# Routing of a mixture-of-experts layer: VectorE's chain in one piece or in three

## The diff under test

The one function `places`, which VectorE runs behind step 0 of the first group, becomes three: `block_ends` behind step 0, `positions` behind step 1, `experts_of_blocks` behind step 2. `pos_ready` is now counted up by the second position cast, and not by `after`, which has moved into the third part. No instruction is added or dropped; the one wait behind `pos_ready` on VectorE itself is now a wait in its own chain.

```diff
-            def places():
+            end = ends[1][:, PADE:]
+
+            def block_ends():
 
                 ch.wait()
                 ch.link(v.tensor_scalar(cnt_i[:], counts[:, B * E:], float(P - 1), None, ALU.add))
...
                     i = 1 - i
-                end = ends[i][:, PADE:]
+                assert i == 1
                 ch.link(v.tensor_tensor(begin[:], end, blocks[:], ALU.subtract))
                 ch.link(v.tensor_scalar(begin[:], begin[:], float(P), None, ALU.mult))
+
+            def positions():
                 ch.link(v.tensor_tensor(rank[:], counts[:, 0:B * E].rearrange("p (b e) -> p b e", b=B), begin[:].unsqueeze(1).to_broadcast([P, B, E]), ALU.add))
                 for hot, pos in ((hot1, pos1), (hot2, pos2)):
                     ch.link(v.tensor_tensor(prod[:], hot[:], rank[:], ALU.mult))
                     ch.link(v.tensor_reduce(posf[:], prod[:], AX.X, ALU.add))
-                    ch.step(v.tensor_copy(pos[:], posf[:]))
-                    ch.wait()
-                v.tensor_tensor(after[:], c32[:, C_IOTAB:C_IOTAB + BLK].unsqueeze(2).to_broadcast([P, BLK, E]),
-                                end.unsqueeze(1).to_broadcast([P, BLK, E]), ALU.is_ge).then_inc(pos_ready, 1)
-
-                v.wait_ge(pos_ready, 1)
+                    if pos is pos1:
+                        ch.step(v.tensor_copy(pos[:], posf[:]))
+                    else:
+                        v.tensor_copy(pos[:], posf[:]).then_inc(pos_ready, 1)
+
+            def experts_of_blocks():
+                ch.link(v.tensor_tensor(after[:], c32[:, C_IOTAB:C_IOTAB + BLK].unsqueeze(2).to_broadcast([P, BLK, E]),
+                                end.unsqueeze(1).to_broadcast([P, BLK, E]), ALU.is_ge))
                 ch.link(v.tensor_reduce(eid[:], after[:], AX.X, ALU.add))
...
                     expert_lo(idx, n % 2)
-                    if late and i == 0 and n == 0:
-                        places()
+                    if late and i == 0 and n < 3:
+                        (block_ends, positions, experts_of_blocks)[n]()
```

## The computation

```python
def moe_forward(hidden_states, router_w, w1, w2, w_gate, w_up, w_down):
    x = hidden_states.reshape(-1, h)                      # 2048 rows of 256
    logits = x @ router_w                                 # 8 experts
    top_logits, top_indices = jax.lax.top_k(logits, TOPK) # 2 of them
    scores = jax.nn.softmax(top_logits, axis=-1)
    flat_idx = top_indices.reshape(-1)
    sorted_pos = jnp.argsort(flat_idx, stable=True)
    permuted = x[sorted_pos // TOPK]
    expert_ids = flat_idx[sorted_pos]
    ...
    for e in range(E):
        mask = (expert_ids == e)[:, None]
        f1 = permuted * mask @ w1[e]
        g, u = jnp.split(f1, 2, axis=-1)
        act = jax.nn.silu(g) * u
        out = out + jnp.where(mask, act @ w2[e], 0.0)
    unperm = jnp.zeros_like(out).at[sorted_pos].set(out)
    combined = (unperm.reshape(T, TOPK, h) * scores[..., None]).sum(axis=1)
    shared = jax.nn.silu(x @ w_gate) * (x @ w_up) @ w_down
    return (combined + shared).reshape(b, s, h)
```

## Where the time went without the edit

| | us |
|---|---|
| median of 3 runs (lowest to highest) | 798.56 (797.57 to 799.04) |
| the profiled execution's own time | 799.64 |
| its span in the profile | 797.7 |
| busy in the span: TensorE, VectorE, ScalarE, GpSimd | 698.9, 532.9, 447.7, 343.2 |

### Profiler output for the unedited kernel

The page is one execution under the profiler, slowest core; times in us unless marked ns, Lnnn a source line. Parts: engine busy times, 40 slices in busy tenths (PEclk is TensorE's granted clock), DMA queues, the critical chain, the costliest instruction groups (busy, mean ns, idle before and its releaser), DMA issues.

```text
span 797.7 us, 19458 instructions
## 1 busy us (share of the span) xinstructions
PE 698.9 (88%) x6011; PEld 473.2 (59%) x6012; DVE 532.9 (67%) x1165; ACT 447.7 (56%) x880; POOL 343.2 (43%) x338
## 2 busy tenths in 40 slices
PE   3689999999996779978999999998998899647885
PEld 2457767767764636544666666665656799534443
DVE  6778887878894774533344534433777888878885
ACT  3377887778785534424555555654333433147774
POOL 3055566566564027500344444423670465313332
PEclk9689999999998579999999999999999999859999
DMA  6634334334320014411354445445652270000001
GB/s 187 198 109 130 109 114 118 107 115 124 114 69 2 20 57 142 136 36 34 99 166 158 146 154 166 151 138 187 205 192 88 96 231 1 0 1 8 26 27 47
DMA packets 60515, 83.97 MB, mean 105 GB/s; under 512 B 7986, under 2 KB 45618, under 8 KB 60468
## 3 DMA queue, kind: packets, MB, share of 16 engines
q1 hardware_dynamic: 57396, 74.98, 30.1%
q0 software_dynamic: 3072, 8.39, 3.0%
HBM read 49.01 MB, written 29.10 MB: 98 GB/s over the span
## 4 chain that ended last, share of the span: by engine, by line
PE 60%; DVE 20%; issue 8%; ACT 7%; DMA 2%; DVEq 1%; POOL 1%; ACTq 1%; PEldq 0%; POOLq 0%; PEld 0%; SPq 0%
PE ps L1623 6%; PE ps L1625 6%; PE ps L1624 6%; PE ps L1680 5%; PE ps L1752 5%; PE ps L1682 4%; PE ps L1681 4%; DVE smax L1137 3%; PE ps L1753 2%; PE ps L1692 2%; PE ps L1567 2%; PE ps L1552 2%; PE ps L1532 2%; PE ps L1568 2%; ACT probs L870 2%
## 5 line engine op out<-in xcount | busy, mean ns | idle before, releaser
L718 POOL TENSOR_TENSOR plo<-probs,phi 128x512 f16<-128x512 f32 x96 | 115.9, 1217 | 82.6 <-ACT probs L870 81.9
L1258 DVE SCALAR_TENSOR_TENSOR act<-ps,sil 128x512 f32<-128x512 f32 x71 | 48.9, 689 | 125.8 <-ACT sil L899 125.8
L899 ACT ACTIVATE sil<-ps 128x512 f32<-128x512 f32 x71 | 42.3, 596 | 107.8 <-PE ps L1682 63.6
L867 ACT ACTIVATE phi<-ps 128x512 f16<-128x512 f32 x128 | 77.6, 606 | 34.0 <-PE ps L1568 32.8
L760 POOL TENSOR_TENSOR kvs<-wstage 128x512 f32<-128x512 f32 x32 | 39.6, 1238 | 131.0 <-DMA wstage<-in_keys 83.2
L1137 DVE TENSOR_REDUCE smax<-ps 128x4 f32<-128x512 f32 x128 | 85.7, 680 | 6.3 <-PE ps L1554 6.3
L1262 DVE TENSOR_TENSOR alo<-act,ahi 128x512 f16<-128x512 f32 x71 | 60.5, 851 | 30.7 <-ACT ahi L905 30.7
L870 ACT ACTIVATE probs<-ps 128x512 f32<-128x512 f32 x128 | 77.4, 605 | 1.6 <-POOL plo L718 1.6
L905 ACT ACTIVATE ahi<-act 128x512 f16<-128x512 f32 x71 | 44.7, 629 | 51.6 <-DVE act L1258 50.9
L1680 PE MATMUL ps<-whi,xshi 128*128 x156 | 60.4, 387 | 3.9 <-DVE xslo L1317 3.9
L1552 PE MATMUL ps<-mqk,c 128*128 128x512 f16 x128 | 51.1, 399 | 12.0 <-issue 7.3
(11 more groups left out here) (253 smaller groups left out, 2084.1 us busy)
## 6 DMA issues: line engine op xcount, KB each, us to landing
wstage<-in_experts SPq DMA_DIRECT2D x32, 384.0 KB, 3.3
kv_rows<-kvs SPq DMA_DIRECT2D x32, 384.0 KB, 2.5
kv<-kv_rows SPq DMA_DIRECT2D x16, 768.0 KB, 4.4
xs<-x_rows SPq DMA_DIRECT2D x39, 128.0 KB, 2.1
y_rows<-ys SPq DMA_DIRECT2D x39, 128.0 KB, 1.7
x_rows<-zeros SPq DMA_DIRECT2D x7, 640.0 KB, 4.8
wstage<-in_experts SPq DMA_DIRECT2D x16, 192.0 KB, 2.5
ctxT<-in_ctxT SPq DMA_DIRECT2D x8, 256.0 KB, 2.6
```

The source lines that it names most:

```text
L718: pool.tensor_tensor(plo[:, tr % 4, :], probs[:, tr % 2, :], phi[:, tr % 4, :], ALU.subtract).then_inc(plo_ready[0], 1)
L867: a.activation(phi[:, tr % 4, :], ps[:, 2 + tr % 2, :], ACT.Exp, scale=SCALE)
```

## Expected

TensorE bounds the shared experts, except for one stall behind VectorE's routing chain. The stall's 7.8 us less 1.6 us of remaining waits gives 6.2 us less: 792.4 us, range 790.7 to 794.8.

## Timing with the edit

The edit saved 0.88% of the run time.

| | before | after |
|---|---|---|
| median, us (6 runs each) | 798.07 (796.54 to 799.29) | 790.40 (788.31 to 792.67) |
| ratio, 95% interval | | 0.9912 (0.9891 to 0.9932) |
| span of the profiled execution, us | 797.7 | 788.9 |
| TensorE busy / mean granted clock | 698.9 / 0.939 | 693.1 / 0.947 |

The kernel is faster by 0.9%: 7.0 us by the ratio, 7.7 us between the medians. The profiled pair differs by 8.8 us.

What follows compares the result with a forecast made beforehand.

Steps and rivals of the forecast that it cites:

- What the stall cost: TensorE before shared step 3, behind VectorE's routing chain: 4.9 us of waiting and 2.9 us of slow clock, 7.8 us in all.
- What would be left of the waits: TensorE after the change: waits of 0.2 us before step 3, 0.2 us before step 4, 1.2 us before step 5.
- That short waits cost no clock: Shared steps after the change: waits of about 1.9 us left the clock up, so none left should cost clock.
- That the rest moves forward whole: Work behind the shared-expert stall: it is TensorE's and should move forward whole, with 6.2 us less.
- The way to the other side: Routed experts wait for the later scatter or block loads, longer low clock: about 801 us; slower by over 0.2%: 0.02.
- many microseconds to spare: Scatter of rows: starts about 1.5 us later, with many microseconds left before its rows are read.

Runs made afterwards that it cites:

- two parts: Changed kernel with block ends and positions together behind step 0, experts of blocks and shares behind step 1, against the kernel before; 791.52 us, ratio 0.9925 (0.99 to 0.995).

## Looking back

### Why the prediction was right, and which term was too large

**What the stall cost.** The prediction said that TensorE idles because VectorE does the 6.6 us routing chain ahead of the product that shared step 3 waits for, and that this costs 4.9 us of waiting and 2.9 us of low clock. That is what the runs show. With the chain put back in one piece behind step 0 the kernel took 797.14 us, a ratio to the kernel before of 0.9989 (0.9968 to 1.0011). With the chain and the wait as before, but TensorE kept busy by 40 extra matmuls that do no work of the kernel, the next step took 3.91 instead of 6.77 us, the stretch from the counting matmuls to the end of the first group was 2.86 us shorter, and the ratio was 0.9973 (0.9951 to 0.9996): that is the low clock alone. The change removes both: the main cause of the 0.9912 (0.9891 to 0.9932) is 4.92 + 2.87 = 7.79 us of stall, of which 0.70 us is left, 7.09 us less in that stretch (34.54 to 27.45 us).

**What would be left of the waits.** This term was too large. The prediction counted 0.2, 0.2 and 1.2 us before steps 3, 4 and 5, 1.6 us in all; measured are 0.14, 0.01 and 0.55 us, 0.70 us. The 1.2 us doesn't follow from the prediction's own figures: 1.8 us of VectorE's own work and 2.8 us for the third part are 4.6 us, 0.7 us more than TensorE's 3.9 us. Those figures would have come close, but only by luck, because their errors cancel. VectorE's own work was 1.99 us behind step 1 (288.12 to 290.11) and 2.05 us behind step 2 (291.89 to 293.94), more than 1.8. The positions took 1.78 and not 2.04 us, since the chain no longer waits for each position cast before it goes on, and the third part took 2.54 and not 2.75 us; one multiplication in it took 0.23 and not 0.47 us, and no run shows why. The gain was put at 6.2 us, against 7.1 us in the trace and 7.0 us by the ratio (5.4 to 8.7). The time predicted, 792.4 us, is 2.0 us above the median of 790.40 us, which lies 0.3 us below the lower end of the range, 790.7 us. By the ratio it is 791.0 us from the median of before measured beside it (798.07 x 0.9912), and 791.5 us from the 798.56 us that the forecast started from.

**That short waits cost no clock.** Right for the change: with 0.70 us of waits every step there ran at the upper level. The prediction rested this on waits of about 1.9 us among the routed blocks of the kernel before, and that reading was too generous. The chain has a gap of 1.9 us there, but small matmuls ran into it, and TensorE itself was idle for 1.27 us. Its row, and the window of the gap (us; busy us and instructions of TensorE matmul, weight load, VectorE, ScalarE and GpSimd; granted clock, DMA share, GB/s):

```profile
368.64 0.39 PE L1680 MATMUL ps<-whi,xshi 128*128 x1 [1.27 <-DVE xslo L1317]
```

```profile
366.70:368.60 1.90, 0.67 (x11) 0.48 (x8) 1.02 (x2) 1.38 (x3) 0.00 (x0) 1.00 0.21 69
```

The gap before it (1.61 us idle, up to 363.94 us) follows matmuls at the lower level, so it can't show that a wait leaves the clock up. A kernel with two parts, whose longest idle time was 1.5 us, kept its clock. With the chain in one piece behind step 1, the idle time of 2.4 us did bring the clock down, for 1.7 us of cost. So there was less room than the prediction took for granted.

**That the rest moves forward whole.** Right. The first conversion of a routed block starts at 348.1 us and not at 356.3 us, 8.2 us earlier: 7.1 us of the stretch and 1.0 us that this execution was ahead when it began. From VectorE's adding the first group to X to that conversion it is 35.9 us in both. In all six profiles the time from there to the end is 440.3 to 441.9 us.

**The way to the other side.** The prediction's main rival was that the later scatter of rows by GpSimd delays the routed experts. The scatter did start later against the counting matmuls, by 1.3 us (8.14 against 6.80 us behind them); the prediction said 1.5. It did not hold TensorE up. The rows of the first block are fetched at 336.2 us, before the change at 342.0 us, where the fetch stood behind the late weights in the queue; a fetch takes about 2 us to land, and TensorE takes up the rows at 347.0 us. GpSimd's row of the scatter, after the change:

```profile
L750 POOL DMA_INDIRECT x_rows<-xnorm,pos x32: 956/960/1340, 292.9 to 333.2; - x32
```

What the prediction called many microseconds to spare is gone at one point: the fetch of the first rows now waits 2.3 us for the end of the scatter, as SyncE's waits after the change show. In the kernel before, SyncE shows no wait for the scatter. The room that counts, some 9 us, is from the landing of these rows to their use.

```profile
SPq L617 <- DMA x_rows<-xnorm,pos: 2.3, 1, 2.3
```

**What the clock of a matmul looks like.** The chain of waits puts a matmul of 512 columns at 0.43 us at the lower level and 0.22 us at the upper. The Trainium skill, TensorE: Matmul & The Clock Gate, section "Wait — 56ns, not 53.3ns?", gives 426.7 and 215.7 ns from start to start for the same matmul; the trace agrees.

### What to carry to other kernels

An engine that works in order may carry side work ahead of a product that the engine which sets the pace waits for. The cost is then not the length of the side work, but by how much each piece exceeds the slack of its step. Here TensorE's step is 3.9 us and VectorE's own work about 2.0 us, so the slack is 1.9 us. Pieces of 1.8 us left waits of 0.14 and 0.01 us; pieces of 2.5, 2.6 and 3.6 us left 0.55, 0.70 and 1.69 us.

The place counts too. With the chain of 6.2 us in one piece, moved one step later, TensorE needs the product 3.9 us later but VectorE reaches the chain only 2.0 us later, and the wait fell from 4.49 to 2.57 us. With the same instructions and signals, the stretch took 34.05 us in one piece, 31.02 us in one piece a step later, 29.63 us in two parts (0.48 us of it a wait ahead of the chain) and 27.45 us in three.

A stall of TensorE is to be priced with the low clock behind it, and that is not in proportion: 2.9 us on top of a wait of 4.9 us, 1.7 us on top of 2.6 us, and nothing on top of 1.7 us.

### What was not expected of the hardware

The clock fell during work and not at the restart. With the chain in one piece behind step 1, TensorE had been idle for 2.4 us. Windows of that kernel: the wait, the 0.8 us behind it, the low stretch, and what follows (same columns as above).

```profile
293.40:296.00 2.60, 0.19 (x3) 0.01 (x1) 2.36 (x10) 0.00 (x0) 1.96 (x2) 1.00 0.14 50
296.00:296.80 0.80, 0.80 (x4) 0.40 (x5) 0.51 (x2) 0.77 (x2) 0.49 (x2) 0.99 0.05 15
296.80:300.30 3.50, 3.50 (x11) 1.20 (x9) 2.34 (x4) 1.39 (x3) 2.86 (x3) 0.51 0.65 195
300.30:308.00 7.70, 7.70 (x49) 4.67 (x48) 3.70 (x6) 3.28 (x6) 5.90 (x6) 1.00 0.44 148
```

The granted clock goes from 0.99 to 0.51, that is from 2.4 to 1.2 GHz, in the middle of back-to-back matmuls. One execution shows this, so whether a wait of this length always does it stays open.

The same code also got its clock back at different moments. From VectorE's copy of the logits to the last counting matmul, with the same instructions in every kernel, the six profiles have 6.71, 7.20, 7.25, 7.38, 7.84 and 7.93 us: up to 1.2 us by how soon the clock came up in steps 0 and 1. The windows of just this work, before and then with two parts, the longest and the shortest:

```profile
277.90:285.80 7.90, 7.90 (x26) 3.03 (x25) 6.34 (x22) 3.14 (x5) 0.00 (x0) 0.65 0.00 1
```

```profile
276.10:282.80 6.70, 6.70 (x26) 2.71 (x25) 5.88 (x22) 2.35 (x4) 0.00 (x0) 0.77 0.00 1
```

TensorE is busy for all of both, and time times granted clock is the same, 7.90 x 0.65 = 5.1 us and 6.70 x 0.77 = 5.2 us: the whole difference is the clock.

A difference of one microsecond between two single profiles of this kernel is therefore not yet an effect of a change. The stretch behind the counting matmuls, with its waits taken apart, leaves this part out.
